# Second graph layer's weighted sums: from scattered rows to a walk over overlapping edge and node tiles

**Profile.** How to read it: one execution, slowest core, us unless ns; L and a number is a source line. 1 busy time by engine, 2 the same in 40 slices (tenths; PEclk the granted TensorE clock), 3 DMA queues, 4 the chain that set the end, 5 groups by cost and what they waited for, 6 DMA issues and landing times. The chain is left out here.

```text
span 4795.1 us, 69851 instructions
## 1 busy us (share of the span) xinstructions
PE 3045.6 (64%) x16562; PEld 2740.9 (57%) x16562; DVE 2892.1 (60%) x7464; ACT 1089.7 (23%) x2578; POOL 3094.0 (65%) x2659
## 2 busy tenths in 40 slices
PE   5666640000199957887887877788888886555553
PEld 2344430000188847777777877788887875444442
DVE  8855530000566669999999995666666665444442
ACT  0244430000133334554544544000000001111110
POOL 0277777777000047777777775777777774888887
PEclk9856555555555559999999998999999996555555
DMA  1144433444166655555555553444444444555554
GB/s 44 53 105 107 106 79 103 107 107 107 49 191 197 196 149 177 165 173 172 164 176 168 170 171 125 132 131 132 131 132 131 131 128 91 103 100 104 100 103 60
DMA packets 640562, 608.12 MB, mean 127 GB/s; under 512 B 126139, under 2 KB 482672, under 8 KB 640256
## 3 DMA queue, kind: packets, MB, share of 16 engines
q1 hardware_dynamic: 256352, 294.79, 21.0%
q0 software_dynamic: 125440, 157.78, 16.1%
q10 hardware_dynamic: 258720, 154.97, 10.5%
HBM read 369.31 MB, written 238.48 MB: 127 GB/s over the span
## 5 line engine op out<-in xcount | busy, mean ns | idle before, releaser
L1007 POOL DMA_INDIRECT n_t<-scratch_T,n_idx x392 | 491.1, 1253 | 619.7 <-DMA n_idx<-scratch_sums_idx 513.1
L862 POOL DMA_INDIRECT out<-b_mean,b_idx x392 | 640.0, 1633 | 181.1 <-issue 93.6
L1156 PE MATMUL a_psK<-WE,a_kTm 128*128 128x128 f32 x6272 | 755.4, 284 | 0.0
L1156 PEld LDWEIGHTS a_psK<-WE,a_kTm 128*128 128x128 f32 x6272 | 748.5, 201 | 0.0
L1082 PE MATMUL n_psQ<-WN_hi,n_hi 128*128 128x384 f32 x1568 | 577.2, 368 | 231.5 <-DVE n_lo L996 171.8
L826 PE MATMUL b_ps<-b_msg,b_adj 128*128 128x132 f32 (+1 forms) x1568 | 411.2, 443 | 343.4 <-DVE b_msg L780 343.2
L826 PEld LDWEIGHTS b_ps<-b_msg,b_adj 128*128 128x128 f32 x1568 | 353.2, 329 | 394.7 <-issue 364.6
L404 POOL DMA_INDIRECT scratch_E<-n_drows,n_idx x392 | 382.8, 977 | 295.2 <-DVE n_drows L394 180.7
L1082 PE MATMUL n_psQ<-WN_lo,n_hi 128*128 128x384 f32 x1568 | 566.3, 361 | 0.0
L1082 PE MATMUL n_psQ<-WN_hi,n_lo 128*128 128x384 f32 x1568 | 565.7, 361 | 0.0
L1169 DVE SCALAR_TENSOR_TENSOR a_kTm<-a_et,a_psT 128x512 f32<-128x512 int32 x784 | 477.3, 682 | 139.0 <-PE a_psT L1147 139.0
(11 more groups left out here) (148 smaller groups left out, 4981.3 us busy)
## 6 DMA issues: line engine op xcount, KB each, us to landing
n_x<-in_x SPq DMA_DIRECT2D x196, 256.0 KB
b_m<-scratch_M SPq DMA_DIRECT2D x196, 256.0 KB
b_drow<-in_dst_flat SPq DMA_DIRECT2D x196, 256.0 KB
scratch_KV<-n_qkv ACTq DMA_DIRECT2D x98, 512.0 KB
scratch_T<-b_out SPq DMA_DIRECT2D x98, 272.0 KB
scratch_HA<-n_rows ACTq DMA_DIRECT2D x98, 264.0 KB
n_ha<-scratch_HA SPq DMA_DIRECT2D x98, 264.0 KB
scratch_M<-a_srow ACTq DMA_DIRECT2D x98, 256.0 KB
```

The lines of the kernel that those rows point to most:

```text
L862: pool.indirect_dma_start(table[:, :], bass.IndirectOffsetOnAxis(ap=idx[b.slot(4)][:, g:g + 1], axis=0), mean[b.slot(4)][:, g, :], None, c ...
L1007: pool.indirect_dma_start(t0[b.slot(4)][:, g, :], None, d["T0"][:, :], bass.IndirectOffsetOnAxis(ap=idx[b.slot(4)][:, g:g + 1], axis=0)).t ...
L1156: mm = pe.matmul(psK[b.slot(2)][:, g, :], kTm[b.slot(2)][:, t, g * P:(g + 1) * P], keep["WE"][:, t, :], start=(t == 0), stop=(t == ETYPES ...
```

**Old kernel.**

- time, median of 3 (lowest, highest): 4804.33 us (4802.82, 4805.63)
- span of the profiled execution: 4795.1 us
- busy: TensorE, VectorE, ScalarE, GpSimd: 3045.6, 2892.1, 1089.7, 3094.0 us
- the two last stages, by the timeline: softmax from 3988.75 us, sums from 4011.36 us to the end

**Reference program.**

```python
scores = jnp.sum(q_dst * k_t, axis=-1) / scale * mu[edge_type]
seg_max = jnp.maximum(jax.ops.segment_max(scores, dst, num_segments=N), -1e9)
exp_s = jnp.exp(scores - seg_max[dst])
seg_sum = jax.ops.segment_sum(exp_s, dst, num_segments=N)
attn = exp_s / (seg_sum[dst] + 1e-10)
out = jax.ops.segment_sum(V[src] * attn[:, None], dst, num_segments=N)
return x + out            # x: what the first layer left
```

**Modification.** The softmax stage of the second layer (`edge_softmax`) now also sums the exponentials in both directions and divides, so each edge has its final weight. `segment_sums` is no longer used for the second layer. Edge tiles (392) and node tiles (392) are walked in one merged order of 784 steps; each step is one pair of an edge tile and a node tile whose ranges may overlap. The order is data, so `plan_steps` computes it on the chip: which edge tile, PSUM bank, next bank and node tile belong to each step, kept as small tables. In `merge_sums` VectorE makes one 128x128 matrix for each step, the weight where an edge's destination is the column's node; TensorE multiplies it with the edge tile's V rows into the node tile's bank, and with an identity matmul puts the first layer's rows `x1` of the next node tile into that tile's bank. TensorE reads the tables into registers, four steps at a time, and takes its operands' addresses from them. ScalarE copies four finished banks at a time, and plain DMAs store them to `out`. The first layer's result goes to a scratch tensor `x1` in place of `out`. Lines that are only "..." stand for what is left out.

```diff
+STEPS = 2 * NT
+BANKS = 8
+VSLOTS = 16
+XSLOTS = 16
...
+def plan_steps(nc, sem, d, keep):
+
+
+    H2 = STEPS // 2
+    with ExitStack() as ctx:
...
+                for k in range(K):
+                    dve.tensor_scalar(passed[:, k, :], s_n[0:Q, :], ends[:, k:k + 1], None, ALU.is_gt).then_inc(S["passed"], 1)
+                for k in range(K):
+                    dve.tensor_scalar(reached[:, k, :], s_n[0:Q, 0:NT], tile_n[:, k:k + 1], None, ALU.is_ge).then_inc(S["passed"], 1)
...
+                    dve.tensor_scalar(hot[:, k, :], jn[0:Q, :], jcol[:, k:k + 1], None, ALU.is_equal).then_inc(S["hot"], 1)
+                dve.tensor_scalar(jc[:, :], jn[:, :], float(NT - 1), None, ALU.min).then_inc(S["it"], 1)
+                dve.wait_ge(S["it"], 1)
+                dve.tensor_tensor(it[:, :], s_n[:, :], jc[:, :], ALU.subtract).then_inc(S["it"], 1)
...
+                for v in range(4):
+                    dve.tensor_copy(keep["slots"][:, :, v, :], row_i[:, v, :].rearrange("o (c k) -> o c k", k=4)).then_inc(S["tab"], 1)
+                jc4 = jc[0:1, :].rearrange("o (c k) -> o c k", k=4)
+                it4 = it[0:1, :].rearrange("o (c k) -> o c k", k=4)
+                dve.tensor_scalar(keep["needs"][:, :, 0:1], jc4[:, :, 3:4], 1.0, None, ALU.add).then_inc(S["tab"], 1)
+                dve.tensor_scalar(keep["needs"][:, :, 1:2], it4[:, :, 3:4], 2.0, None, ALU.add).then_inc(S["tab"], 1)
...
+                    dve.scalar_tensor_tensor(out=keep["step_dst"][:, h], in0=it[:, h], scalar=-float(P), in1=psD[i][:, 0:H2],
+                                             op0=ALU.mult, op1=ALU.add).then_inc(S["tab"], 1)
...
+                        pe.matmul(psJ[i][:, 0:H2], ones[:, :], passed[:, k, i * H2:(i + 1) * H2], start=(k == 0), stop=(k == K - 1))
...
+                        mm = pe.matmul(psD[i][:, 0:H2], drow_n[:, k, :], hot[:, k, i * H2:(i + 1) * H2], start=(k == 0), stop=(k == K - 1))
...
+def edge_softmax(nc, sem, ident, d, SC, least, keep):
...
+                dve.wait_ge(S["exp"], 1)
+                for k in range(K):
+                    for ins in sum_scans(k, (0.0, 0.0)):
+                        ins.then_inc(S["sum"], 1)
...
+                    for ins in sum_scans(k, (sum_in[:, k:k + 1], sum_in[:, K + k:K + k + 1])):
+                        ins.then_inc(S["sum2"], 1)
+                dve.wait_ge(S["sum2"], 2 * K)
+                dve.scalar_tensor_tensor(out=tot[:, :, :], in0=sums[0][:, :, :], scalar=1e-10, in1=sums[1][:, :, :],
+                                         op0=ALU.add, op1=ALU.add).then_inc(S["tot"], 1)
+                dve.wait_ge(S["tot"], 1)
+                dve.tensor_tensor(tot[:, :, :], tot[:, :, :], row[:, :, :], ALU.subtract).then_inc(S["tot"], 1)
+                dve.wait_ge(S["tot"], 2)
+                dve.reciprocal(scan[0][:, :, :], tot[:, :, :]).then_inc(S["inv"], 1)
+                dve.wait_ge(S["inv"], 1)
+                dve.tensor_tensor(tot[:, :, :], row[:, :, :], scan[0][:, :, :], ALU.mult).then_inc(S["alpha"], 1)
...
+                pe.wait_ge(S["alpha"], 1)
+                for i in range(2):
+                    for k in range(K):
+                        mm = pe.matmul(ps[2 + i][:, 0:H2], tot[:, k, :], hot[:, k, i * H2:(i + 1) * H2], start=(k == 0), stop=(k == K - 1))
+                    mm.then_inc(S["step_t"], 1)
...
+def merge_sums(nc, one, ring, ident, d, keep):
+    with ExitStack() as ctx:
+        def sb(name, shape, dt=F32):
+            return ctx.enter_context(nc.sbuf_tensor(f"g_{name}", shape, dt))
+        v, x1 = sb("v", [P, VSLOTS, P]), sb("x1", [P, XSLOTS, P])
+        adj, col_i, col = sb("adj", [P, 8, P]), sb("col_i", [P, P], I32), sb("col", [P, P])
+        out = [sb(f"out{s}", [P, G, P]) for s in range(4)]
+        ps = ctx.enter_context(nc.psum_tensor("g_ps", [P, BANKS, 512], F32))
+        v_ld, x_ld, out_st = ring("g_v_ld", 4), ring("g_x_ld", 4), ring("g_out_st", 4)
+        v_ready, node_ready, taken = one("g_v_ready")[0], one("g_node_ready")[0], one("g_taken")
+        adj_done, adj_free, walked = one("g_adj_done")[0], one("g_adj_free")[0], one("g_walked")[0]
+        col_set = one("g_col_set")[0]
+        v_flat, x_flat = v[:, :, :].rearrange("p s f -> p (s f)"), x1[:, :, :].rearrange("p s f -> p (s f)")
+        ps_flat = ps[:, :, :].rearrange("p b f -> p (b f)")
+        def later(b, n):
+            return not isinstance(b.m, int) or U * b.m + b.c >= n
+        with nc.Block() as block:
+            @block.sync
+            def _(sp):
+                def load(b):
+                    if later(b, 4):
+                        gone = sp.value_load(keep["edge_end"][0:1, bass.ds(b.at(1) - 4, 1)], min_val=1, max_val=STEPS)
+                        sp.wait_ge(walked, gone)
+                    s = b.slot(4)
+                    sp.dma_start(v[:, s * G:(s + 1) * G, :].rearrange("p g f -> p (g f)"), rows_of(d["M"], b.at(ROWS))).then_inc(v_ld[s], 16)
+                def landed(b):
+                    wait(sp, v_ld, b, 16)
+                    sp.sem_inc(v_ready, G)
+                staged(sp, (0, load), (2, landed))
+            @block.scalar
+            def _(act):
+                def take(b):
+                    s, first = b.slot(4), b.slot(2) * G
+                    end = act.value_load(keep["node_end"][0:1, bass.ds(b.at(1), 1)], min_val=1, max_val=STEPS)
+                    act.wait_ge(walked, end)
+                    wait(act, out_st, b.before(4), 16)
+                    act.activation(out[s][:, :, :], ps[:, first:first + G, 0:P], ACT.Copy).then_inc(taken[0], 1)
+                def load(b):
+                    s = b.slot(4)
+                    act.dma_start(x1[:, s * G:(s + 1) * G, :], d["x1"][bass.ds(b.at(ROWS), ROWS), :].rearrange(
+                        "(g p) f -> p g f", g=G)).then_inc(x_ld[s], 16)
+                def landed(b):
+                    wait(act, x_ld, b, 16)
+                    wait(act, taken, b.before(2))
+                    act.sem_inc(node_ready, G)
+                def store(b):
+                    wait(act, taken, b)
+                    act.dma_start(d["out"][bass.ds(b.at(ROWS), ROWS), :].rearrange("(g p) f -> p g f", g=G),
+                                  out[b.slot(4)][:, :, :]).then_inc(out_st[b.slot(4)], 16)
+                def last_banks(b):
+                    if isinstance(b.m, int) and U * b.m + b.c == NB - 1:
+                        act.wait_ge(taken[0], NB - 1)
+                        act.sem_inc(node_ready, G)
+                staged(act, (4, take), (0, load), (2, landed), (3, last_banks), (5, store))
+                all_landed(act, out_st, 16)
+            @block.gpsimd
+            def _(pool):
+                pool.iota(col_i[:, :], pattern=[[1, P]], base=0, channel_multiplier=0).then_inc(col_set, 1)
+            @block.vector
+            def _(dve):
+                dve.wait_ge(col_set, 1)
+                dve.tensor_copy(col[:, :], col_i[:, :]).then_inc(col_set, 1)
+                dve.wait_ge(col_set, 2)
+                dve.sem_inc(adj_free, 8)
+                with dve.Fori(0, STEPS // 8) as m:
+                    for half in range(2):
+                        dve.wait_ge(adj_free, m * 8 + 4 * half + 4)
+                        for k in range(4 * half, 4 * half + 4):
+                            s = m * 8 + k
+                            dve.tensor_scalar(adj[:, k, :], col[:, :], keep["step_dst"][:, bass.ds(s, 1)], keep["step_w"][:, bass.ds(s, 1)],
+                                              ALU.is_equal, ALU.mult).then_inc(adj_done, 1)
+            @block.tensor
+            def _(pe):
+                def table(name, row, n, low, high):
+                    return nc.values_load_multi_w_load_instructions(
+                        keep[name][0:1, bass.ds(row, n)], engines=(PE_ENGINE,), min_val=low, max_val=high,
+                        skip_runtime_bounds_check_because="the table holds slots of a ring")[1]
+                pe.wait_ge(node_ready, G)
+                pe.matmul(ps[:, 0, 0:P], ident[:, :], x1[:, 0, :], start=True, stop=True)
+                with pe.Fori(0, STEPS // 8) as m:
+                    for half in range(2):
+                        slot = table("slots_flat", (m * 2 + half) * 16, 16, 0, 15)
+                        need = table("needs_flat", (m * 2 + half) * 8, 2, 1, STEPS)
+                        pe.wait_ge(v_ready, need[0])
+                        pe.wait_ge(node_ready, need[1])
+                        pe.wait_ge(adj_done, m * 8 + 4 * half + 4)
+                        for k in range(4):
+                            edge, bank, ahead, node = slot[k], slot[4 + k], slot[8 + k], slot[12 + k]
+                            pe.matmul(ps_flat[:, bass.ds(nc.s_assert_within(bank, 0, BANKS - 1, skip_runtime_bounds_check_because="a bank") * 512, P)],
+                                      adj[:, 4 * half + k, :], v_flat[:, bass.ds(edge * P, P)], start=False, stop=True,
+                                      skip_group_check=True).then_inc(adj_free, 1)
```

(253 more changed lines are left out.)

4 lines of the change are left out of this document (added).

**Estimate beforehand.** The prediction took GpSimd's scatters to bind the last stage before, and TensorE's sequencer after: 4804 - 784 + 60 for plan and softmax + 560 to 570 for the walk, about 4645 us, range 4490 to 4860 us.

**Effect.** Change in run time: +12.2%.

| | before | after |
|---|---|---|
| time, median of 3 (lowest, highest) | 4804.33 us (4802.82, 4805.63) | 5391.65 us (5389.79, 5392.15) |
| span of the profiled execution | 4795.1 us | 5390.4 us |
| plan and softmax of the second layer | 22.6 us (softmax alone) | 81.4 us |
| last stage | 783.7 us | 1313.0 us |

The ratio of after to before is 1.1221, with a 95% interval from 1.1201 to 1.1241: 587 us slower, above the whole predicted range. The last stage gained 529 us and the plan with the softmax 59 us: 588 of the 595 us by which the two profiled spans differ. The other 7 us lie in the stages before.

A forecast was written before the change was run, and what follows sets the result against it.

The forecast's parts named there:

- GpSimd's scatters bind the last stage: Last stage before the change: 392 scatters on GpSimd, two microseconds each, set its 784 us, and the change removes them all.
- the plan and the longer softmax: Second layer's softmax stage: about fifty more VectorE operations and a few engine round trips, 60 us over today's 23.
- VectorE, ScalarE and the transfers fit beside TensorE: New walk: VectorE's matrices, about 250 us, ScalarE's 98 copies and 77 MB of plain transfers all fit beside TensorE.
- reading 18 values and making 16 addresses is the limit itself: New walk, TensorE's sequencer: register reads and operand addresses set the pace, about 2.9 us per four steps, 570 us.
- 1568 matmuls at 256 ns are 401 us: New walk, TensorE: 1568 fp32 matmuls of 128 columns take 401 us at half clock, or 190 us at 0.95 clock.
- the 724 us that would break even: New walk: the time that would cancel the gain, 784 us less 60 us, put at 3.7 us per four steps.
- The other side: New walk: register reads do not overlap with matmuls, 4.5 us per four steps, 880 us, about 4960 us; slower, chance 0.15.

**Why the prediction was wrong.**

The main cause: before each group of four steps TensorE reads 18 table values into registers, and its own instructions (these reads, the addresses, the issue of eight matmuls and the way back to the loop's start) take 6.7 us a group, 1313 us for the stage. The reads alone are about 4.7 us of that: with a fixed order in place of the data's, the first step came 5.28 us after the first matmul of the walk where the reads were kept, and 0.59 us after it without them. With the reads and the register-made addresses replaced by that fixed order, all semaphores, matmuls and transfers kept, the kernel took 4435.5 us, against 5391.65 us with them; with the fixed order and the reads kept it took 5143.4 us. The kernel before took 4804.33 us, so in the fixed order the reads alone turn a gain into a loss.

- That GpSimd's scatters bind the last stage and that its 784 us go: right. GpSimd is idle in the new stage.
- That the plan and the longer softmax take 60 us over the old 23 us: right. They took 81.4 us where the old softmax took 22.6 us, 59 us more.
- That VectorE, ScalarE and the transfers fit beside TensorE: right. VectorE's matrices took 217 us in a stage of 1313 us, and ScalarE's copies 58 us. Without the reads all of it also fitted in a stage of 362 us.
- That reading 18 values and making 16 addresses is the limit itself, at about 2.9 us for four steps, 570 us in all: this is the step that failed, by its size. That TensorE's own instructions are the limit was right; four steps took 6.7 us, and the stage 1313 us. No row of the kernel before has a register read of TensorE, and no row or run gives 2.9 us. One more read of 16 values cost 3.8 us a group (748 us in all), so this read alone is dearer than the whole term; one more of two values cost 0.54 us (107 us in all).
- How the reads and the matmuls overlap is seen at the start of the walk, where TensorE has only one matmul before it: from that matmul to the first step's took 5.39 us with the two reads, 9.21 us with the 16-value read made twice, and 0.59 us without reads. So the reads and the first addresses cost some 4.8 us on an empty engine. In the middle of the walk the pause is 3.17 us, so about a third lies beside the last group's matmuls. An added read is paid in full all the same, 3.82 us at the start as in the middle, because it adds to the row of instructions that sets the pace.
- That 1568 matmuls at 256 ns are 401 us: mis-sized by the count, without effect on the time. The count in the rows is one of records, and an fp32 matmul leaves two; in the kernel before, 784 matmuls of the two layers stand as 1568. The walk has 3136 records. At the pace assumed, 256 ns, they would be 803 us, more than the 724 us that would break even; at the 111 ns of the run without reads they are 348 us. The walk's matmuls took some 690 us, and lay beside TensorE's other instructions.
- The lower clock is not a second cost. With the pauses the granted clock was about 0.6, without reads 1.00, but groups whose matmuls took 2.05 us and groups whose matmuls took 3.78 us were followed by the next group at the same spacing (7.16 and 7.21 us on average at the loop's end). After shorter matmuls the pause was longer by as much.
- The other side, given a chance of 0.15, was that reads do not overlap with matmuls, at 4.5 us for four steps and 880 us for the stage. The stage took 1313 us, and the reads did run partly beside the matmuls; what it had nearer to the truth is the price, and that was still too low.

Wait on other engines as the cause is ruled out: with all semaphores kept and only the reads added to the fixed order, the pause came back, and the kernel took 708 us more. The making of addresses in registers is a smaller part: the kernel with reads and nearly all addresses constant was 248 us faster than the changed one. Some 84 us of that come from its loop, which ends after 32 steps in place of 8; the other 164 us are addresses or the fixed order, and the two were not told apart.

The Trainium skill, in "Runtime: NRT & Kernel Launch", section "Instruction fetch mechanics", gives about 200 ns for each sequencer register loaded, even in bulk. It speaks of loads from HBM; here, from SBUF, 748 us / 196 / 16 = 0.24 us a value bears it out in size. The Trainium skill, in "DMA: Bandwidth & Descriptors", section "Latency and other measured facts", gives a tensor_load a floor of about 600 ns; the added read of two values cost 0.54 us in the steady walk, near that, but 3.8 us for 16 values shows that the number of values counts for far more than the floor.

**What to carry to other kernels.**

Count the values that an engine reads into registers inside its loop, price them one by one, and ask what that engine does meanwhile: work that no busy time shows can set the pace of a whole stage, and the profile names it only as idle time ended by "issue". Before multiplying a pace by a count, check on a known loop how many records one operation leaves, so that both count the same thing. Before charging a pause and the slower matmuls around it as two costs, compare how far apart groups start when their matmuls are short and when they are long: where the spacing is the same, the matmuls are not what the stage waits for.

**What the runs showed of the hardware.**

- Reading registers from a table in SBUF on TensorE cost about a quarter of a microsecond for each value (3.8 us for 16, 0.54 us for two). Both cost as much in the steady walk as on an empty engine at its start.
- Groups of eight fp32 matmuls behind such reads started 6.10 us apart within an iteration of the loop and about 7.2 us apart from one iteration to the next, so the way back to the loop's start cost about 1.1 us. The 7.2 us were the same whether the matmuls took 2.05 us (granted clock 1.00) or 3.78 us (0.50).
- Without pauses, fp32 matmuls of 128x128 by 128 columns ran at 111 ns a record, 223 ns a matmul, at a granted clock of 1.00, while the transfers moved 220 GB/s beside them.
